# The end of a four-part graph network: two accumulators for 32 segment additions, and a fifth set on TensorE

## The edit

The last group has five sets, and its blocks come in another order. The 32 segment additions go in turn to `x` and to `h`, which ScalarE clears in the third group once nobody reads it any more; each addition waits for the one before the last instead of the last. Two additions of 128x512 then fold `h` into `x`. The registers for the addresses are loaded in one load behind the last row's addition, as before.

```diff
-         [4, 0, 5, 1, 6, 2, 7, 3]]
-SETS_OF = [8, 7, 6, 6, 4]
+         [3, 0, 4, 1, 5, 6, 7, 2]]
+SETS_OF = [8, 7, 6, 6, 5]
...
+        spare_zero, placed = sem("spare_zero"), sem("placed")
...
                 zero_sums(g)
+                if g == 2:
+                    act.wait_ge(h_kept, 16 * NT)
+                    act.wait_ge(picked, BY_PE)
+                    act.activation(h[:].rearrange("p t d -> p (t d)"), zero.to_broadcast([P, NT * D]),
+                                   ACT.Copy).then_inc(spare_zero, 1)
...
                     if g == GROUPS - 1 and i:
-                        turn_sums((0, 2, 4)[i - 1], (2, 4, 6)[i - 1])
+                        turn_sums((0, 2, 4, 5)[i - 1], (2, 4, 5, 6)[i - 1])
...
             dve.load(set_regs, set_path[:])
+            dve.wait_ge(spare_zero, 1)
             for at, k in enumerate(OUT_ORDER):
                 dve.wait_ge(sums_turned, max(at + 1, (2, 2, 4, 4)[at] if at < 4 else 0))
                 turned = set_bank(k).rearrange("p (t c) -> p t c", t=NT)
                 for q in range(4):
-                    o = x[:, :, bass.ds(bounded(set_regs[4 * k + q]), EXT)]
-                    link(dve.tensor_tensor(o, o, turned[:, :, q * EXT:(q + 1) * EXT], ALU.add))
+                    n = 4 * at + q
+                    if n >= 2:
+                        dve.wait_ge(placed, n - 1)
+                    o = (h if q % 2 else x)[:, :, bass.ds(bounded(set_regs[4 * k + q]), EXT)]
+                    dve.tensor_tensor(o, o, turned[:, :, q * EXT:(q + 1) * EXT], ALU.add).then_inc(placed, 1)
+            dve.wait_ge(placed, 4 * SETS)
+            for t in range(NT):
+                ins = dve.tensor_tensor(x[:, t, :], x[:, t, :], h[:, t, :], ALU.add)
+            link(ins)
```

## What the kernel has to compute

```python
x1 = x_nodes[src].reshape(-1, N_SEG, EXTENT)      # N_SEG = 16, EXTENT = 32
x2 = x_edges.reshape(-1, N_SEG, EXTENT)
i1, i2, i3 = (path_indices[:, 0], path_indices[:, 1], path_indices[:, 2])
contrib = path_coeffs[None, :, None] * x1[:, i1, :] * x2[:, i2, :]
edge_out = jnp.zeros((x2.shape[0], N_SEG, EXTENT), x_nodes.dtype).at[:, i3, :].add(contrib)
out = jnp.zeros((n_nodes, OP_SIZE), x_nodes.dtype).at[dst].add(edge_out.reshape(-1, OP_SIZE))
...
x = x + _L3_gnn_ref(h, edge_attr_512, ...)
```

## Where the time went without the edit

| | |
|---|---|
| median of three runs | 839.76 us (839.28 to 840.13) |
| profiled execution, its own time | 840.28 us |
| its span in the trace | 838.5 us |
| TensorE busy, share of the span | 784.4 us, 94% |
| VectorE busy, share of the span | 601.4 us, 72% |
| ScalarE busy, share of the span | 220.0 us, 26% |
| chain that ended last | TensorE 74%, VectorE 14%, issue 5% |

### Profiler output for the unedited kernel

The page is one execution under the profiler, slowest core; times in us unless marked ns, Lnnn a source line. Parts: engine busy times, 40 slices in busy tenths (PEclk is TensorE's granted clock), DMA queues, the critical chain, the costliest instruction groups (busy, mean ns, idle before and its releaser), DMA issues.

```text
span 838.5 us, 11005 instructions
## 1 busy us (share of the span) xinstructions
PE 784.4 (94%) x3172; PEld 530.8 (63%) x3172; DVE 601.4 (72%) x1575; ACT 220.0 (26%) x458; POOL 126.9 (15%) x150
## 2 busy tenths in 40 slices
PE   6889999999898999999999999889999999999978
PEld 3557667667566666667567564566686685685753
DVE  8776676675686544453553563789999999999995
ACT  7623123123121311311311312403404304305200
POOL 5000000000101000000000001611441361441000
PEclk9999999999999999999999999899999999999989
DMA  4912333323131433333342100751632443330000
GB/s 167 347 63 102 113 103 110 113 82 131 63 134 64 162 113 126 119 113 121 118 146 80 63 1 25 228 173 51 200 102 80 138 134 104 111 88 0 1 0 25
DMA packets 39335, 88.39 MB, mean 105 GB/s; under 512 B 3986, under 2 KB 4319, under 8 KB 39295
## 3 DMA queue, kind: packets, MB, share of 16 engines
q1 hardware_dynamic: 34656, 72.72, 25.4%
q0 software_dynamic: 4640, 15.21, 6.1%
HBM read 86.86 MB, written 1.05 MB: 105 GB/s over the span
## 4 chain that ended last, share of the span: by engine, by line
PE 74%; DVE 14%; issue 5%; DVEq 3%; ACT 2%; POOL 1%; ACTq 0%; another core or an unknown queue 0%; POOLq 0%
PE PS L764 44%; PE PS L1085 15%; PE PS L1071 11%; DVE big L1539 2%; PE PS L773 2%; DVE tail L1530 1%; PE PS L936 1%; DVE x L1602 1%; PE PS L885 1%; DVEq L1502 1%; PE PS L799 1%; DVEq L1506 1%; DVE big L1226 1%; PE PS L981 1%; DVE big L1276 1%
## 5 line engine op out<-in xcount | busy, mean ns | idle before, releaser
L764 PE MATMUL PS<-big 128*128 128x512 f32 (+1 forms) x368 | 137.1, 524 | 1.7 <-DVE big L1430 1.7
L1530 DVE SCALAR_TENSOR_TENSOR tail<-big,coef 128x448 f32 (+3 forms) x208 | 125.2, 614 | 5.0 <-issue 4.7
L1539 DVE TENSOR_TENSOR big<-big,tail 128x448 f32 (+3 forms) x208 | 115.3, 554 | 3.6 <-DVE tail L1530 2.4
L764 PEld LDWEIGHTS PS<-big 128*128 128x128 f32 x368 | 67.4, 190 | 63.4 <-issue 54.8
L764 PE MATMUL PS<-hT,big 128*128 128x256 f32 (+1 forms) x512 | 87.0, 329 | 4.4 <-ACT hT L687 4.4
L585 POOL DMA_INDIRECT big<-h_rows,src_i x58 | 75.1, 1295 | 83.4 <-PE PS L1071 60.8
L764 PEld LDWEIGHTS PS<-hT,big 128*128 128x128 f32 x512 | 77.5, 191 | 15.2 <-ACT hT L687 7.3
L555 POOL TENSOR_TENSOR rstd<-var,minus_half 128x1 f32<-128x1 f32 x34 | 20.5, 605 | 409.9 <-DVE var L1136 409.8
L1071 PE MATMUL PS<-big,hotd_more 128*128 128x512 f32 x152 | 66.0, 592 | 0.0
L1085 PE MATMUL PS<-hotd_more,tail 128*128 128x256 f32 x280 | 64.6, 386 | 0.0
L1085 PEld LDWEIGHTS PS<-hotd_more,tail 128*128 128x128 f32 x280 | 54.6, 195 | 7.9
(11 more groups left out here) (210 smaller groups left out, 1110.1 us busy)
## 6 DMA issues: line engine op xcount, KB each, us to landing
big<-in_edge_attr_dram SPq DMA_DIRECT2D x32, 512.0 KB, 3.5
big<-in_L_gnn_vn_W_dram SPq DMA_DIRECT2D x12, 1024.0 KB, 5.4
big<-in_L_gnn_m_w_dram SPq DMA_DIRECT2D x8, 1024.0 KB, 5.3
big<-in_L_gnn_gcn_W_dram SPq DMA_DIRECT2D x7, 1024.0 KB, 5.2
big<-in_L_gnn_wv_dram SPq DMA_DIRECT2D x4, 1024.0 KB, 5.3
big<-in_L_gnn_wq_dram SPq DMA_DIRECT2D x4, 1024.0 KB, 5.0
big<-in_L_gnn_wk_dram SPq DMA_DIRECT2D x4, 1024.0 KB, 5.1
big<-in_L_gnn_wo_dram SPq DMA_DIRECT2D x4, 1024.0 KB, 5.3
```

What stands on the lines that cost most here:

```text
L764: return pe.matmul(o, lhsT, rhs, start=start, stop=stop)
L1530: dve.scalar_tensor_tensor(out=prod[:, slot, tiles, :], in0=xs[:, tiles, bass.ds(i1, EXT)], scalar=coef[:, row:row + 1], in1=xe[:, tiles, ...
L1539: dve.tensor_tensor(o, o, prod[:, slot, tiles, :], ALU.add)._wait_ge(path_step, max(product_at[slot], added_at[0])).then_inc(path_step, 1)
```

## Timing with the edit

Change in run time: -0.3%.

The changed kernel took 836.86 us (median of eight runs, 836.78 to 837.62), the kernel before 839.36 us (median of eight, 838.62 to 840.13). The ratio is 0.997, with a 95% interval of 0.9961 to 0.9979, so the whole interval lies on the faster side. The difference of the medians is 2.5 us.

A forecast was written before the change was run, and what follows sets the result against it. The prediction took TensorE's two half sums to set the end: 2.1 us earlier through the fifth set, plus some 0.2 us because the last addition no longer queues, giving 837.4 us, range 836.5 to 838.8; chance of faster 0.72.

The forecast's parts named there:

- The main cause: Last group: fifth set starts VectorE's split rows about 2.1 us earlier; TensorE's half sums then set the end, at about 832.8.
- that term: VectorE's last group: four full rows (4.2 us) go, four products (1.96 us) come; split rows start about 2.1 us earlier.
- TensorE had room for the set: TensorE takes the extra set in its 5.81 us idle stretch; five sets with turns end at about 811, just before needed.
- The wait was not hidden: VectorE's segment additions: two accumulators hide the wait for the one before, so 32 times 222 ns is 7.1 us.
- The end of the folds: VectorE: additions from about 821.1, two folds costing about 1.3 us, end at 829.7, three microseconds ahead of TensorE.
- The last 0.2 us: At the end: some 0.2 us gained because the last addition no longer queues behind the one for tile 0.
- The way to the other side: Additions stay at 0.36 us, issue-limited; folds add 1.3 us; TensorE's fifth set 2 us late: 840.5 us; chance of slower 0.04.
- The clearing of the second accumulator: ScalarE in the third group: clearing costs about a microsecond, off the path.

## Afterwards

### Why the prediction was right

The forecast was 837.4 us, the measured time 836.86 us. Of the 0.54 us between them, 0.40 us is the starting point: the forecast went out from 839.76 us, the median of three runs, while the median of eight is 839.36 us. In gain the forecast was 2.36 us and the measurement 2.50 us.

**The main cause: the fifth set takes work from VectorE that stood ahead of both ends.** At the end two engines work side by side: TensorE makes the node sums of the last twelve rows in two halves, the half sums, and VectorE makes its 32 segment additions. Both have to wait for rows that VectorE makes. The prediction said that four rows fewer and four products more on VectorE bring both forward by 2.1 us, and that TensorE's half sums then set the end. Counted from VectorE's products for the third set of the last group, TensorE's half sums started 2.45 us earlier in the changed kernel (22.51 instead of 24.96 us). With the fifth set and its order of blocks alone, all additions still in one chain, the half sums came forward by the same 2.45 us and the additions by 2.55 us; the stretch to the end was 2.54 us shorter than before, against 2.83 us with the whole change, and the kernel took 836.84 us. With the two accumulators alone that stretch was 0.08 us shorter; an estimate without the later half sums of that run, told below, is 0.45 us. The two ends had lain close together, TensorE done at 834.97 and VectorE's additions at 834.60, so a change that moves only VectorE's gains little. What moving only TensorE's would have gained was not tried, nor was the new order of blocks without the set.

**The size of that term was a little low.** It was put at 2.1 us and measured 2.45 us. Four rows were put at 4.2 us, a third of twelve rows in 12.62 us, and the four products at 1.96 us; that makes 2.24 us, so 0.14 us of the difference is the subtraction. What remained measured more favourably: eight rows in two stretches of 4.12 us (790.10 to 794.22, 796.14 to 800.26), so 12.62 - 8.24 = 4.38 us went, and the added set cost 1.92 us. The long run of twelve rows had held a stall in the middle of a block of eight, which the four-row pieces don't have. In VectorE's timeline of the kernel before, this is the one addition in that run with idle time of its own in front of it:

```profile
800.72 0.56 DVE L1539 TENSOR_TENSOR big<-big,tail 128x384 f32 x1 [0.42 <-DVE tail L1530]
```

**TensorE had room for the set.** The prediction put the end of five sets and their turns at 811, just before they are needed. In the changed kernel they end at 809.93, which is 811.0 on the time scale of before, and TensorE then waits 0.42 us for VectorE. The prediction left out that the filled stretch also keeps the clock: before, behind 5.81 us without a matmul, the granted clock was 0.50, the lower of its two levels (1.2 instead of 2.4 GHz), and the last set took 7.5 us instead of 5.4 us. In the trace of the kernel before this cost nothing by itself. With that stretch filled by matmuls whose results nobody reads the clock stayed at 1.00, but TensorE waited 1.98 us for VectorE, and the end came as far behind the third set as before (49.54 against 49.58 us). TensorE and VectorE had been tied there too. The turns behind the slow last set ended at 813.94, VectorE's last addition for the first half at 813.82, as TensorE's and VectorE's timelines of the kernel before show:

```profile
809.37 3.92 PE L1085 MATMUL PS<-hotd_more,tail 128*128 128x256 f32 x16
813.12 0.82 PE L1096 MATMUL PS<-ident,big 128*128 128x128 f32 x6
...
813.07 0.75 DVE L1539 TENSOR_TENSOR big<-big,tail 128x192 f32 x2
```

The fifth set moves both.

**The wait was not hidden but shared by two additions, and the time saved becomes another wait.** The prediction expected 7.1 us for 32 additions, one behind the other at 222 ns, with the wait hidden. They took 6.27 us, and the step to that number was wrong. In one chain an addition started 0.36 us behind the last one. With two accumulators the additions to `x` start 0.36 us behind each other too (819.58, 819.94), 0.43 us where the next bank begins (820.37), and so do those to `h`; the two chains interleave, an addition to `h` starting 0.14 or 0.15 us behind one to `x`, before that one's 0.22 us are over. So the wait still sets the pace, for two additions at a time: 0.195 us on average instead of 0.222 us. Putting back only the wait for the one before brought 0.36 us and more a start, at the same 0.22 us each, so the wait was the cost, not the issue of instructions. The end of the folds was put at 829.7, where the prediction's own terms add up to 829.5; it came at 827.18, or 828.25 on the time scale of before. But VectorE then stood 3.57 us idle for TensorE, and with the accumulators alone the stretch to the end was only 0.08 us shorter. There TensorE's last set, at the lower clock, took 7.97 us, so that the half sums started 0.37 us later than in the kernel before (25.33 against 24.96 us behind the third set) and took back most of what the end had gained.

**The last 0.2 us did not reach the time.** The prediction gave 0.2 us to the last addition, which no longer queues behind that for the first tile. In the span something of this size is there: with the fifth set in, the accumulators shorten the stretch to the end from 47.04 to 46.75 us, by 0.29 us. About half of it is the queue: from TensorE's last matmul to the issue of the last output it is 0.75 us (831.45 to 832.20) with the accumulators and 0.89 us (832.06 to 832.95) without. The rest lies behind that issue. Yet the times are equal (836.84 us without them, 836.86 us with them, though from two series). The time of an execution exceeds its span by 1.83 us without the accumulators and by 2.16 us with them (medians of the runs), which takes the 0.29 us back. What lies in that difference the trace does not show, and it was not tried. So that the forecast's total gain of 2.36 us came within 0.14 us of the measured 2.50 us is in part luck: one term was 0.35 us too small and one of 0.2 us did not count.

**The way to the other side did not come.** It needed additions at 0.36 us in spite of two accumulators and a late fifth set. With the changed kernel's wait put back to the one before, which is the first half of it, the stretch to the end was 2.12 us longer, three quarters of the 2.83 us. The clearing of the second accumulator, put at about a microsecond of ScalarE off the path, took 1.04 us there, and from the last group's first set to its third the time stayed as it was (30.85 against 30.86 us).

### What to carry to other kernels

Where two engines end within half a microsecond of each other, look for work that stands ahead of both: here the half of the change that nearly halved the time of VectorE's additions bought idle time, and the half that gave four of VectorE's rows, ahead of both ends, to an idle TensorE bought 2.54 of the 2.83 us. Filling TensorE's idle stretch with a set taken from VectorE moved its last work forward and kept its clock, where filling it with matmuls whose results nobody reads kept the clock and only made TensorE wait 1.98 us. For a chain of short additions into one tile, a second accumulator saved 5.2 us of VectorE for 1.3 us of folds; in time that counts only as far as no other engine ends at the same point.

### What the runs showed of the hardware that was not expected

Two VectorE additions of 128x64 in flight overlap: each takes 0.22 us in the trace, and the second starts 0.14 us behind the first. The Trainium skill, in "VectorE: DVE Perf Modes", section "Two Vector instructions with no wait between them", says that an instruction that is held starts only when all earlier ones have finished, and that, by its model, this goes by the quadrants of 32 partitions in which its operands start and those before it started. Here all tiles cover the same 128 partitions, so by that rule nothing is held, and the trace agrees: 0.14 us is less than the 0.22 us of the first addition.

An addition that waits for another starts 0.36 us behind it, though that one takes 0.22 us, whether the other is the last one (kernel before) or the one before the last (changed kernel). The same page of the Trainium skill, section "The DRAIN you can't avoid", found for eight copies that a semaphore after each costs nothing extra. For additions that wait on the semaphore of the one before, the runs differ from that, and the measurement decides: 0.38 us a start with the wait for the one before, 0.20 us (6.05 us over 31 starts) with the wait for the one before that.

The loss behind an idle stretch is not the same each time: behind the same 5.81 us without a matmul, the last set took 7.5 us in the kernel before and 7.97 us (803.77 to 811.74) with the accumulators alone. For its first 4 us the granted clock was 0.50 in both; in the 1.5 us behind these it was 0.94 in the kernel before and 0.63 with the accumulators alone. Why it came back later was not tried.
